# Issuing the second half of x ahead of the wait for the gather, in a conditioned mixture-of-experts kernel

### Which function is being tuned?

```python
def cond(x, conditions, weights):            # x: 32 x 32 x 256, weights: 200 x 32 x 32
    w = weights[conditions]
    return jnp.einsum('bct,bcd->bdt', x, w)

def ffn(h, ...):                             # N = 1024 tokens, H = 256, E = 64, I = 64
    x = h.reshape(N, H)
    logits = x @ gate_w.T
    topv, topi = jax.lax.top_k(logits, 8)
    W = zeros((N, E)).at[arange(N)[:, None], topi].set(softmax(topv))
    gu = jnp.einsum('nh,eih->nei', x, gu_w)
    gate, up = gu[..., :I], gu[..., I:]
    out = jnp.einsum('nei,ehi->nh', silu(gate) * up * W[:, :, None], dp_w)
    sh_out = (silu(x @ sh_gate_w.T) * (x @ sh_up_w.T)) @ sh_down_w.T
    return out + sigmoid(x @ sh_gate1_w.T) * sh_out

out = x + ffn(cond(x, itok, cond_weights), ...)
```

### What does the change do?

The second load of x is issued directly behind the first; the wait for the gather stands behind it.

```diff
             load_x(0)
+            load_x(1)
             sp.wait_ge(gather_in, 16)
-            load_x(1)
             load_gu(0, 0)
             load_gu(1, 1)
             sp.dma_start(sh_gu_raw[:, :], sh_gu_w).then_inc(sh_gu_in, 16)
```

### What did one profiled run look like?

How to read it: one execution, slowest core, us unless ns; L and a number is a source line. 1 busy time by engine, 2 the same in 40 slices (tenths; PEclk the granted TensorE clock), 3 DMA queues, 4 the chain that set the end, 5 groups by cost and what they waited for, 6 DMA issues and landing times.

```text
span 287.8 us, 4454 instructions
## 1 busy us (share of the span) xinstructions
PE 280.2 (97%) x1264; PEld 231.9 (81%) x1264; DVE 187.8 (65%) x263; ACT 115.6 (40%) x215; POOL 109.1 (38%) x73
## 2 busy tenths in 40 slices
PE   7699999999999999999999999999999999999995
PEld 7578878788888888888888888888888888888883
DVE  2888588865756576666656676667656766576553
ACT  2468554334334433344344334343344233433340
POOL 2000396524443444334433443344434443344330
PEclk9999999999999999999999999999999999999999
DMA  3632589554332344444233344443233454433003
GB/s 101 219 91 57 138 272 247 149 128 127 86 112 79 114 119 128 128 128 116 83 107 95 109 128 128 128 110 114 91 103 98 123 128 128 128 91 89 2 0 146
DMA packets 17600, 33.55 MB, mean 117 GB/s; under 512 B 2650, under 2 KB 8282, under 8 KB 17596
## 3 DMA queue, kind: packets, MB, share of 16 engines
q1 hardware_dynamic: 17548, 33.37, 41.1%
q0 software_dynamic: 48, 0.13, 0.1%
HBM read 32.18 MB, written 1.31 MB: 116 GB/s over the span
## 4 chain that ended last, share of the span: by engine, by line
PE 90%; DMA 3%; ACT 2%; DVE 2%; issue 1%; POOL 0%; SPq 0%; DVEq 0%; POOLq 0%
PE acc L624 10%; PE acc L626 10%; PE acc L625 10%; PE gate_ps L624 10%; PE gate_ps L626 10%; PE gate_ps L625 10%; PE up_ps L624 9%; PE up_ps L626 9%; PE up_ps L625 9%; PE acc L635 1%; DMA gathered<-in_cond_w,table_row 1%; DMA route_bc<-routing_dram 1%; DMA routing_dram<-route_t 1%; DVE turned L446 1%; DMA itok_sb<-in_itok 1%
## 5 line engine op out<-in xcount | busy, mean ns | idle before, releaser
L295 POOL TENSOR_TENSOR inter<-inter,route_bc 128x512 f32<-128x512 f32 x64 | 104.5, 1634 | 166.5 <-DVE inter L486 160.2
L486 DVE TENSOR_TENSOR inter<-silu_sb,up_ps 128x512 f32<-128x512 f32 x64 | 44.0, 688 | 72.5 <-PE up_ps L626 69.5
L336 ACT ACTIVATE silu_sb<-gate_ps 128x512 f32<-128x512 f32 x64 | 38.2, 598 | 99.9 <-PE gate_ps L626 99.8
L492 DVE TENSOR_TENSOR inter_lo<-inter,inter_hi 128x512 fp32r<-128x512 f32 x64 | 76.3, 1194 | 0.1
L624 PE MATMUL acc<-inter_hi,dp_hi 128*128 128x512 f32 x128 | 50.0, 391 | 0.2 <-DVE inter_lo L492 0.2
L624 PE MATMUL gate_ps<-h_hi,gu_hi 128*128 128x512 f32 x128 | 50.0, 391 | 0.0
L624 PE MATMUL up_ps<-h_hi,gu_hi 128*128 128x512 f32 x128 | 49.9, 390 | 0.0
L626 PE MATMUL gate_ps<-h_hi,gu_lo 128*128 128x512 f32 x128 | 49.8, 389 | 0.0
L626 PE MATMUL up_ps<-h_hi,gu_lo 128*128 128x512 f32 x128 | 49.8, 389 | 0.0
L625 PE MATMUL acc<-inter_lo,dp_hi 128*128 128x512 f32 x128 | 49.8, 389 | 0.0
L625 PE MATMUL gate_ps<-h_lo,gu_hi 128*128 128x512 f32 x128 | 49.8, 389 | 0.0
(11 more groups left out here) (74 smaller groups left out, 199.6 us busy)
## 6 DMA issues: line engine op xcount, KB each, us to landing
route_bc<-routing_dram SPq DMA_DIRECT2D x60, 256.0 KB, 3.8
gu_raw<-in_gu_w SPq DMA_DIRECT2D x32, 256.0 KB, 3.4
dp_raw<-in_dp_w SPq DMA_DIRECT2D x32, 128.0 KB, 2.0
x_sb<-in_x SPq DMA_DIRECT2D x2, 512.0 KB, 3.6
route_bc<-routing_dram SPq DMA_DIRECT2D x8, 128.0 KB, 3.0
xt_sb<-in_x_t SPq DMA_DIRECT2D x1, 1024.0 KB, 7.1
out_t<-out_sb SPq DMA_DIRECT2D x3, 256.0 KB, 2.1
routing_dram<-route_t SPq DMA_DIRECT2D x2, 130.0 KB
```

What stands on the lines that cost most here:

```text
L295: pool.tensor_tensor(inter[:, j, :], inter[:, j, :], route_bc[:, s, half * HALF:(half + 1) * HALF], ALU.mult).then_inc(weighted, 1)
L336: act.activation(silu_sb[:, j % 2, :], gate_ps[:, j % 2, :], ACT.Silu).then_inc(silu_done, 1)
L486: dve.tensor_tensor(inter[:, j, :], silu_sb[:, j % 2, :], up_ps[:, j % 2, :], ALU.mult).then_inc(gated, 1)
L492: dve.tensor_tensor(inter_lo[:, j, :], inter[:, j, :], inter_hi[:, j, :].bitcast(f32), ALU.subtract).then_inc(inter_ready, 1)
```

### What were the times without the change?

| what | before |
|---|---|
| time, median of 3 runs | 291.12 us (289.3 to 291.4) |
| the profiled execution: its own time, its span | 289.31 us, 287.8 us |
| granted TensorE clock, mean | 1.000 |
| busy, share of the span: PE / PEld / DVE / ACT / POOL | 97% / 81% / 65% / 40% / 38% |
| chain that ended last, by engine | PE 90%, DMA 3%, ACT 2%, DVE 2%, issue 1% |
| DMA moved, mean rate | 33.55 MB, 117 GB/s |

### What did the forecast say?

The prediction took TensorE, 97% busy, to bound the kernel. It summed 291.12 us before, 0.0 gain and 0.4 us for the late gather to 291.5 us, range 289.7 to 293.0 us, with chance 0.94 of within 1%.

### Faster or slower?

Slower: a run takes 0.56% more time than it did.

| what | before | after |
|---|---|---|
| median of 20 runs each, taken together | 290.00 us (289.08 to 291.86) | 291.75 us (289.62 to 294.14) |
| ratio, 95% interval | | 1.0056 [1.0038, 1.0074] |
| the profiled execution: its time, its span | 289.31 us, 287.8 us | 292.67 us, 291.1 us |
| granted TensorE clock in it, mean | 1.000 | 0.994 |
| busy: PE / PEld / DVE / ACT / POOL | 97 / 81 / 65 / 40 / 38% | 97 / 80 / 65 / 40 / 37% |

The change costs 0.6%, which is 1.6 us by the ratio and 1.75 us between the medians. The same instructions run in the same order on every engine but SyncE's queue.

What follows compares the result with a forecast made beforehand.

Steps and rivals of the forecast that it cites:

- No gain from the earlier x: Opening loads: second half of x and the expert weights come earlier, but nothing on the chain waited for them; gain 0.
- The cost lies on the gather, one for one: Head of the chain: another 524 KB of x beside the gather delay it, and everything behind moves with it one for one.
- The gather's lateness as 0.4 us: Gather and x share the DMA engines evenly, so it is late by its own length, 131 KB / 347 GB/s = 0.4 us.
- The clock as a tail case: Gather waits 1.5 us, idle TensorE starts h at 1.2 GHz, its 3.81 us doubling: 296.4 us; slower by over 1%, chance 0.04.
- The starting point: Time of the kernel before, taken as 291.12 us, to which the gain and cost were added; its runs spread over 2.1 us.

### Why was the prediction right in its outcome and wrong in a step?

The prediction was 291.5 us, within 1% of before; the measured times are 291.75 us against 290.00 us, 0.56% slower. The main cause is that the second half of x, queued ahead, holds back the gather on which the whole opening waits: 0.9 to 1.2 us of the 1.6, as measured with warm-ups long enough to hold TensorE's clock. The rest, 0.4 to 0.7 us, comes from that clock, which falls in 17 of 20 runs and before in 15 of 58.

**No gain from the earlier x: right.** It said that the second half of x and the weights were waited for by nothing on the chain. Nothing got shorter: the matmuls of h were one unbroken stretch before (3.81 us), and at a held clock they take 3.81 us in every trace but one (3.74 us, where they start right behind the warm-up).

**The cost lies on the gather, one for one: right.** The gather is the head of the chain, and of its 1.26 us in the profiled execution 1.22 us show in the start of h (9.77 us before, 10.99 us after).

**The gather's lateness as 0.4 us: wrong, and the step that failed.** It took the two queues to share the DMA engines evenly, so that the gather would lose only its own length (131 KB at 347 GB/s), and gave 1.5 us as the bound for standing behind all of x. The trace is nearer to the second: in the 0.75 us in which the gather used to move, 284 packets of x moved and none of its own. With 256 and 512 KB of weights queued ahead as well, its first packets came at 6.25 and 7.25 us in place of 5.75 us. Measured, the lateness is 1.26 us in the trace. In time it is 0.9 to 1.0 us by the ratios of the changed kernel with 28 and 32 warm-up matmuls, which keep the clock out of it, and 1.2 us by the medians against the kernel before with 24 (290.98 and 289.75 us). The Trainium skill ("DMA: Bandwidth & Descriptors", section "Queues, rings and completion order") says that each DMA engine takes turns between the queues that have work, and drains a whole packet of one queue, typically 9 to 17 descriptors, before it switches. The profile's packets of x are pieces of 1 KB. If each is one descriptor, the 284 are 18 for each of the 16 engines (an estimate), one or two packets in the page's sense, so these 0.75 us alone do not speak against the rule. With 512 KB of weights ahead as well, 599 pieces moved from 5.00 to 7.25 us (37 for each engine) and none of the gather's; there the trace does not agree with turns of that length, unless the gather's descriptors had not reached the engines. That they were only 68 to 82% busy from 6.00 to 6.75 us and still moved nothing of it speaks for the latter. Whether its descriptors were held up on the way, no view here shows, and so the cause of the wait stays open; that it comes from the loads queued ahead is shown.

**The clock as a tail case: it came in nearly every run, at half the price.** The prediction put a fall to 1.2 GHz into its worst case, with all of h at half speed (+3.8 us), inside a chance of 0.04. In fact 17 of 20 runs lost clock, and it costs 1.6 us in the profile (5.44 us for h, not 3.81 us), as the clock comes back before h is through: its mean is 0.50 from 12.7 to 14.7 us, 0.69 in the next microsecond and 1.00 from 15.7 us. The longer idle time behind the same warm-up, 3.92 us in place of 2.44 us, is what brings it. The two kernels differ ahead of h in nothing else that TensorE does, and runs that change only the warm-up move the loss with it: with 12 warm-up matmuls in place of 16 and the loads of before, TensorE idles 3.20 us, the clock falls in all 12 runs and the kernel takes 291.42 us; with 24 it idles 1.30 us, the clock holds in all 12 and it takes 289.75 us. Holding the clock in the changed kernel gives back only 0.6 to 0.75 us by the ratios, where 1.6 us in 17 of 20 runs would be 1.4 us. It may be that in other executions the low stretch falls partly into the idle time; no trace of those was taken, so this stays open. Against the kernel before the clock counts for no more than that, because before had the loss too: in 15 of 58 runs whose clock is on record, with a median of 291.42 us against 289.62 us in the other 43.

**The starting point: wrong, and it hid the error.** The prediction began at 291.12 us, the median of three runs, two of which (291.12 and 291.40 us) lie in the range of before's runs with a lowered clock and one (289.30 us) among those without. With 20 runs the median is 290.00 us. The step of +0.4 us that was forecast stands against +1.75 us measured; a starting point 1.1 us too high made the time come out 0.25 us off. That nearness is luck. Three runs that lie 2.1 us apart with a gap between should have been read as two levels, and the cause of the upper one looked for.

The Trainium skill ("TensorE: Matmul & The Clock Gate", section "Part 1: The HAM clock gate") says that the monitor behind the clock runs freely and is not reset when a kernel starts, so that the same kernel can meet it at different points. The runs agree in so far as the kernel before, with 2.44 us of idle time in its trace, had the loss in 15 of 58 runs and not in the others.

### What carries over to other kernels?

A small transfer at the head of the chain can be held back by a bulk load that another queue was given shortly ahead of it: issue bulk loads behind its arrival unless something waits for them, and let the price of the collision range up to the full length of the bulk. Here 512 KB cost 0.8 to 1.8 us at the transpose behind the gather, against 1.5 us for its own length. A delay ahead of the first real matmuls also lengthens TensorE's idle time behind its warm-up. Size the warm-up so that it ends close to the first real work, or the delay can be paid again in clock. Where a few runs of the same kernel fall into two levels, compare the mean granted clock of each run before taking their median as a base.

### What did the runs show of the hardware?

- The gather of 131 KB moved no packet while the other queue still had bulk loads under way: from 5.00 to 5.75 us at 385 GB/s with 512 KB queued ahead, and up to 7.25 us with 1,024 KB, though from 6.00 to 6.75 us the DMA engines were only 68 to 82% busy.
- After the bulk had drained, single packets of both queues trickled in for another microsecond: with 512 KB queued ahead and 28 warm-up matmuls, 20 packets of SyncE's queue and 5 of the gather's between 6.5 and 8.0 us, and the transpose behind the gather began only at 8.31 us.
- With the same 16 warm-up matmuls, the clock fell in 15 of 58 runs where TensorE then idled 2.44 us, and in 17 of 20 where it idled 3.92 us (the idle times each from one trace). With 24 and 28 warm-up matmuls and 1.30 and 1.76 us of idle time it fell in none of 12 runs each.
- The granted clock of a stretch doesn't show the start-up. In the kernel before it reads 1.00 from 3.50 to 5.50 us, while the warm-up does 6 matmul instructions in a microsecond; from 5.50 to 6.50 us, with the same instruction and the same 1.00, it does 11. There the count of instructions tells the speed.
- Mean clocks of 0.993 and 0.994 over the whole execution look like nothing, and mark 1.8 us in the kernel before (291.42 against 289.62 us).
